# Centring in the one-pass float format, a leaky rectifier on ScalarE, and new orders of work on every engine

**Profile.** One profiled execution on the slowest core, in us unless ns is written; L12 is line 12 of the kernel. 1 busy time (PEld: TensorE's weight loads), 2 busy tenths in 40 slices (PEclk: granted clock), 3 DMA queues, 4 the chain that ended last, 5 costly groups with the idle time before them and its releaser, 6 DMA issues.

```text
span 121.0 us, 1848 instructions; the slowest of 8 cores (117.5 to 121.0 us)
## 1 busy us (share of the span) xinstructions
PE 109.3 (90%) x636; PEld 90.5 (75%) x636; DVE 94.8 (78%) x274; ACT 76.9 (63%) x170; POOL 10.6 (9%) x19
## 2 busy tenths in 40 slices
PE   5954999999999999999899999999999999977770
PEld 2414949797888888898799998999996385566660
DVE  0468649749988998979976989889689847899982
ACT  0054237897699879797637787847563282889910
POOL 3042300300000000000000000000000420510300
PEclk9996579999999999999999999999999999999996
DMA  3998980000000000000000000000000000000065
GB/s 60 243 175 47 290 292 5 0 5 0 0 0 3 0 0 5 0 0 0 0 0 0 0 5 0 0 0 3 5 0 0 0 0 0 0 0 0 5 182 165
DMA packets 5336, 4.52 MB, mean 37 GB/s; under 512 B 336, under 2 KB 4816, under 8 KB 5328
## 3 DMA queue, kind: packets, MB, share of 16 engines
q1 hardware_dynamic: 4896, 3.93, 11.3%
q10 hardware_dynamic: 432, 0.48, 3.9%
HBM read 3.36 MB, written 1.05 MB: 36 GB/s over the span
## 4 chain that ended last, share of the span: by engine, by line
PE 71%; ACT 10%; DVE 9%; DMA 4%; SPq 1%; issue 1%; POOL 1%; DVEq 0%
PE ps_a L487 6%; PE ps_a L498 5%; PE ps_a L488 5%; PE ps_b L425 5%; DMA x_b<-in_x 4%; PE ps_b L498 4%; PE ps_b L488 4%; PE ps_b L487 4%; PE ps_a L534 3%; PE ps_b L534 3%; PE ps_a L425 3%; ACT gates_a L620 3%; PE ps_b L512 3%; PE ps_a L512 3%; PE ps_b L520 2%; PE ps_b L513 2%
## 5 line engine op out<-in xcount | busy, mean ns | idle before, releaser
L620 ACT ACTIVATE gates_a<-ps_a,bias 128x256 f32<-128x256 f32 (+2 forms) x39 | 19.9, 567 | 9.2 <-PE ps_a L520 6.9
L620 ACT ACTIVATE gates_b<-ps_b,bias 128x256 f32<-128x256 f32 (+2 forms) x39 | 19.6, 565 | 6.2 <-PE ps_b L520 6.0
L487 PE MATMUL ps_a<-h_hi_a,W_hi 128*128 128x256 f32 (+2 forms) x39 | 12.5, 334 | 0.6 <-DVE h_hi_a L805 0.6
L487 PE MATMUL ps_b<-h_hi_b,W_hi 128*128 128x256 f32 (+2 forms) x39 | 13.0, 346 | 0.0
L488 PE MATMUL ps_a<-h_hi_a,W_lo 128*128 128x256 f32 (+2 forms) x39 | 12.4, 329 | 0.0
L488 PE MATMUL ps_b<-h_hi_b,W_lo 128*128 128x256 f32 (+2 forms) x39 | 12.3, 329 | 0.0
L936 POOL TENSOR_TENSOR rstd_b<-var_b,neg_half 128x4 f32<-128x4 f32 x4 | 4.2, 1046 | 79.2 <-DVE var_b L695 79.2
L498 PE MATMUL ps_a<-h_lo_a,W_hi 128*128 128x256 f32 (+2 forms) x39 | 9.2, 332 | 0.0
L498 PE MATMUL ps_b<-h_lo_b,W_hi 128*128 128x256 f32 (+2 forms) x39 | 9.1, 330 | 0.0
L512 PE MATMUL ps_a<-t_hi_a,W_hi 128*128 128x256 f32 (+2 forms) x24 | 8.5, 359 | 0.0
L487 PEld LDWEIGHTS ps_a<-h_hi_a,W_hi 128*128 128x128 f32 x39 | 7.4, 189 | 1.4 <-DVE h_hi_a L805 0.9
(11 more groups left out here) (175 smaller groups left out, 263.4 us busy)
## 6 DMA issues: line engine op xcount, KB each, us to landing
x_b<-in_x SPq DMA_DIRECT2D x4, 128.0 KB, 3.8
x_a<-in_x SPq DMA_DIRECT2D x4, 128.0 KB, 5.1
xc_a<-in_lstm SPq DMA_DIRECT2D x1, 512.0 KB, 6.4
hT_a<-in_lstm SPq DMA_DIRECT2D x1, 512.0 KB, 7.2
xo_a<-in_lstm SPq DMA_DIRECT2D x1, 512.0 KB, 8.0
out_x<-xo_b SPq DMA_DIRECT2D x2, 192.0 KB, 2.4
out_x<-xo_a SPq DMA_DIRECT2D x2, 192.0 KB, 2.1
xo_b<-in_lstm SPq DMA_DIRECT2D x1, 256.0 KB, 4.8
```

Source lines behind the costliest of these rows:

```text
L487: mm(ps, W_hi[:, p - 1, 0, c], x_hi, start=True, stop=False)
L620: nc.scalar.activation(S.gate[scratch(k)][:, gate, 0:w], S.ps[b.bank][:, 0:w], ACT.Tanh, bias=bias[:, c:c + 1], scale=gate_scale(p, gate)) ...
```

**Starting point.**

| what | us |
|---|---|
| time, median of 2 runs (lowest, highest) | 124.03 (123.67, 124.39) |
| profiled execution: its time | 123.02 |
| its span on the slowest core | 121.0 |
| TensorE busy | 109.3 |
| VectorE busy | 94.8 |
| ScalarE busy | 76.9 |
| granted TensorE clock in the first eight fortieths of the span, tenths | 9 9 9 6 5 7 9 9 |

**Reference program.**

```
x: (128, 128, 128) = (batch, token, feature), adj: (128, 128)
h = max(layernorm(x), 0)
h = relu(adj @ (h @ Wg0 + bg0));  h = relu(adj @ (h @ Wg1 + bg1))
for p in 1..4:                       # LSTM over windows of p tokens, last state written back
    last = lstm(Wih[p-1], Whh[p-1], bias[p-1], h[:, :nw*p].reshape(-1, p, 128))
    h[:, arange(nw)*p + p - 1] = last
x = x + h
h = max(layernorm(x), 0)             # its 1/std is applied after the product with W
Wh = h @ W;  s1 = Wh @ a1;  s2 = Wh @ a2
e = s1[:, :, None] + s2[:, None, :]
e = where(e >= 0, e, 0.2 * e);  e = where(adj == 0, -inf, e)
x = x + softmax(e) @ Wh
```

**Change tried.** The centring product V reads the high and low parts of H, in fp32r, and a centring matrix in fp32r, in the place of H in fp32; the layout of its result is by token and then by batch. For this the last LSTM step of each stream also makes h and l ahead of V. The rectifier of all four halves is ScalarE's Prelu from PSUM, with s1 as its bias; VectorE then finds the negated maximum of each row; the first half is lowered by the bias of four exponentials, the second by one VectorE pass ahead of one exponential. VectorE's items W, add, leaky and max, and the small operations of u and v, are gone. All of the three long lists have a new order, from their first items on. The diff, cut to its core:

```diff
-HALVES_BY_VECTOR = [("A", 1), ("B", 1)]
+LOWERED_BY_VECTOR = [("A", 1), ("B", 1)]
...
 ORDERS = {
-    "tensor": """Bbias.2 BU.0 BU.1 BH.0 BH.1 Bbias.1 BM.0 BM.1 AU.0 BR.0 BR.1 AH.0 Bg.0 Bo.0 AM.0 AU.1 Bg.1 AH.1 AR.0
-        Bo.1 AM.1 Ag.0 Ao.0 AR.1 Bg.2 Ag.1 Bo.2 Ao.1 Bx.3 Bg.3 Bq.3 Ag.2 Ao.2 Bo.3 Ax.3 Ag.3 Aq.3
-        Bg.4 Bo.4 Ao.3 Bx.5 Bg.5 Bq.5 Bo.5 Ag.4 Ao.4 Bx.6 Ax.5 Ag.5 Aq.5 Bg.6 Bq.6 Ao.5 Bo.6 Ax.6
-        Ag.6 Aq.6 Bg.7 Bo.7 Ao.6 Bx.8 Bg.8 Bq.8 Bo.8 Ag.7 Ao.7 Bx.9 Ax.8 Bg.9 Bq.9 Bo.9 Ag.8 Aq.8
-        Ao.8 Bx.10 Ax.9 Bg.10 Bq.10 Ag.9 Aq.9 Bv.0 Ao.9 Bo.10 Ax.10 Bv.1 BT.0 BT.1 Ag.10 Aq.10 BV.0
-        Ao.10 BV.1 Av.0 BW.0 BW.1 AT.0 AT.1 AV.0 BS.0 BW.2 Av.1 AV.1 BS.1 AW.0 AW.1 AW.2 AS.0 BPT.0
-        AS.1 BPT.1 Bout.0 Bout.1 APT.0 Bout.2 APT.1 Aout.0 Aout.1 Aout.2""",
-    "scalar": """Bn.8 Bn.9 BU.0 BU.1 An.8 Bsplit.1 AU.0 BR.0 BR.1 An.9 Bg.0 Bsplit.2 Bo.0 AU.1 Bt.0 Bg.1 AR.0 Bo.1
-        Bt.1 Ag.0 Ao.0 AR.1 At.0 Bg.2 Ag.1 Bo.2 Bt.2 At.1 Ao.1 Bsplit.3 Bg.3 Bq.3 Ag.2 Ao.2 At.2
-        Bt.3 Bo.3 Bsplit.4 Ag.3 Aq.3 Bg.4 Bo.4 Bt.4 At.3 Ao.3 Bg.5 Bq.5 Bo.5 Ag.4 Bt.5 Ao.4 At.4
-        Ag.5 Aq.5 Bg.6 Bq.6 Ao.5 At.5 Bt.6 Bo.6 Ag.6 Aq.6 Bg.7 Bo.7 Bt.7 At.6 Ao.6 Bg.8 Bq.8 Bo.8
-        Ag.7 Bt.8 Ao.7 At.7 Bg.9 Bq.9 Bo.9 Ag.8 Aq.8 Bt.9 Ao.8 At.8 Bg.10 Bq.10 Ag.9 Aq.9 Ao.9 Bo.10
-        Bt.10 At.9 Ag.10 Aq.10 BV.0 BV.1 Ao.10 At.10 BW.0 BW.1 AV.0 BW.2 Bexp.0 AV.1 Blow.0 AW.0
-        AW.1 AW.2 Bexp.1 BPT.0 Aexp.0 Alow.0 BPT.1 Bout.0 Aexp.1 APT.0 APT.1""",
-    "vector": """Bn.0 Bn.1 Bn.2 Bn.4 Bn.3 Bn.5 Bn.8 Bn.9 An.0 An.1 Bbias.0 An.2 An.4 Bbias.3 By.0 By.1 BH.0 An.8 BH.1 An.3
-        Bbias.1 Bbias.2 BM.0 BM.1 An.5 Bsplit.1 An.9 Br.0 Br.1 AH.0 Bi.0 Bsplit.2 AM.0 Bw.0 Bh.0
-        AH.1 Bi.1 Ar.0 Bl.0 AM.1 Bw.1 Bh.1 Bl.1 Ai.0 Ar.1 Aw.0 Bi.2 Ah.0 Al.0 Ai.1 Bw.2 Bh.2 Bl.2
-        Aw.1 Ah.1 Al.1 Bsplit.3 Bi.3 Bf.3 Ai.2 Bc.3 Aw.2 Ah.2 Al.2 Bw.3 Bh.3 Bl.3 Af.3 Ai.3 Bi.4 Ac.3 Bw.4
-        Bh.4 Bl.4 Bsplit.4 Aw.3 Ah.3 Al.3 Bf.5 Bi.5 Bc.5 Ai.4 Aw.4 Bw.5 Ah.4 Al.4 Bh.5 Bl.5 Af.5 Ai.5 Bf.6
-        Ac.5 Bi.6 Bc.6 Aw.5 Ah.5 Al.5 Bw.6 Bh.6 Bl.6 Af.6 Ai.6 Bi.7 Ac.6 Bw.7 Bh.7 Bl.7 Aw.6 Ah.6
-        Al.6 Bi.8 Bf.8 Bc.8 Ai.7 Bw.8 Bh.8 Bl.8 Aw.7 Ah.7 Al.7 Bbias.4 Ay.0 Bi.9 Bf.9 Bc.9 Af.8 Ai.8 Bw.9
-        Ac.8 Bh.9 Bl.9 Ah.8 Aw.8 Al.8 Bf.10 Bi.10 Af.9 Bc.10 Ai.9 Ac.9 Bw.10 Ay.1 Aw.9 Ah.9 Al.9 BT.0
-        BT.1 Bm.0 Bm.1 Bm.2 Ai.10 Af.10 Bm.4 Ac.10 Bm.3 Bm.5 Aw.10 BW.0 AT.0 AT.1 BW.1 Am.0 Am.1
-        Btop.0 Am.4 Am.2 Am.3 Am.5 Badd.1 Bleaky.1 Bmax.0 AW.0 Btop.1 AW.1 Bsub.1 Atop.0 Aadd.1 AW.2
-        BW.2 Aleaky.1 Atop.1 Bout.0 Amax.0 Asub.1 Bout.1 Bout.2 Aout.0 Aout.1 Aout.2""",
+    "tensor": """BU.0 BU.1 BH.0 BH.1 Bbias.2 Bbias.1 BM.0 BM.1 AU.0 BR.0 AH.0 BR.1 AU.1 Bg.0 AM.0 Bo.0 AH.1
+        Bg.1 Bo.1 AR.0 AM.1 Ag.0 AR.1 Ao.0 Bg.2 Ag.1 Ao.1 Bo.2 Bx.3 Bg.3 Bq.3 Ag.2 Ao.2 Bo.3 Ax.3 Ag.3 Aq.3
+        Bg.4 Bo.4 Ao.3 Bx.5 Bg.5 Bq.5 Bo.5 Ag.4 Ao.4 Bx.6 Ax.5 Ag.5 Aq.5 Bg.6 Bq.6 Ao.5 Bo.6 Ax.6 Ag.6 Aq.6
+        Bg.7 Bo.7 Ao.6 Bx.8 Bg.8 Bq.8 Bo.8 Ag.7 Ao.7 Bx.9 Ax.8 Bg.9 Bq.9 Bo.9 Ag.8 Aq.8 Ao.8 Bx.10 Bg.10
+        Bq.10 Bo.10 Ax.9 Ag.9 Aq.9 Ao.9 Bv.0 Bv.1 BT.0 BT.1 Ax.10 Ag.10 Aq.10 Ao.10 BV.0 BV.1 Av.0 BW.0 BW.1
+        BW.2 AT.0 AT.1 AV.0 BS.0 BS.1 Av.1 AV.1 AW.0 AW.1 AW.2 BPT.0 BPT.1 AS.0 AS.1 Bout.0 Bout.1 Bout.2
+        APT.0 APT.1 Aout.0 Aout.1 Aout.2""",
+    "scalar": """Bn.8 Bn.9 BU.0 BU.1 An.8 Bsplit.1 AU.0 An.9 BR.0 Bsplit.2 AU.1 BR.1 Bg.0 Bo.0 Bt.0 Bsplit.3
+        Bg.1 Bo.1 AR.0 Bt.1 Ag.0 AR.1 Ao.0 At.0 Bg.2 Ag.1 Ao.1 Bo.2 Bt.2 At.1 Bg.3 Bq.3 Ag.2 Ao.2 At.2 Bt.3
+        Bo.3 Ag.3 Aq.3 Bg.4 Bo.4 Bt.4 At.3 Ao.3 Bg.5 Bq.5 Bo.5 Ag.4 Ao.4 Bt.5 At.4 Bsplit.4 Ag.5 Aq.5 Bg.6
+        Bq.6 Ao.5 At.5 Bt.6 Bo.6 Ag.6 Aq.6 Bg.7 Bo.7 Bt.7 Ao.6 At.6 Bg.8 Bq.8 Bo.8 Ag.7 Bt.8 Ao.7 At.7 Bg.9
+        Bq.9 Bo.9 Ag.8 Bt.9 Aq.8 Ao.8 At.8 Bg.10 Bq.10 Bo.10 Bt.10 Ag.9 Aq.9 Ao.9 At.9 Ag.10 Aq.10 Ao.10
+        BV.0 BV.1 At.10 BW.0 BW.1 BW.2 AV.0 Bleaky.0 Bleaky.1 AV.1 AW.0 Bexp.0 Bexp.1 AW.1 AW.2 BPT.0 BPT.1
+        Aleaky.0 Aleaky.1 Aexp.0 Bout.0 Aexp.1 APT.0 APT.1""",
+    "vector": """Bbias.0 Bn.0 Bn.1 Bn.2 Bn.4 Bn.3 Bn.5 Bn.8 Bn.9 An.0 An.1 An.2 An.4 Bbias.3 BH.0 An.8 BH.1
+        An.3 Bbias.1 Bbias.2 An.5 BM.0 BM.1 Bsplit.1 An.9 AH.0 Br.0 Br.1 AM.0 Bi.0 Bsplit.2 Bw.0 AH.1 Bh.0
+        Bl.0 Bi.1 Ar.0 AM.1 Bw.1 Bh.1 Bl.1 Ai.0 Ar.1 Aw.0 Ah.0 Bi.2 Al.0 Bsplit.3 Ai.1 Bw.2 Bh.2 Bl.2 Aw.1
+        Ah.1 By.0 Al.1 Bf.3 Bi.3 Bc.3 Ai.2 Aw.2 Ah.2 Al.2 Bw.3 Bh.3 Bl.3 Af.3 Ai.3 Bi.4 Ac.3 Bw.4 Bh.4 Bl.4
+        Aw.3 Ah.3 Al.3 Bf.5 Bi.5 Bc.5 Ay.0 Ai.4 Bw.5 Aw.4 Ah.4 Al.4 Bsplit.4 Bh.5 Bl.5 Af.5 Ai.5 Bf.6 Ac.5
+        Bi.6 Bc.6 Aw.5 Ah.5 Al.5 Bw.6 Bh.6 Bl.6 Af.6 Ai.6 Bi.7 Ac.6 Bw.7 Bh.7 Bl.7 Aw.6 Ah.6 Al.6 Bi.8 Bf.8
+        Bc.8 By.1 Bw.8 Bh.8 Ai.7 Bl.8 Aw.7 Ah.7 Bbias.4 Al.7 Bf.9 Bi.9 Bc.9 Af.8 Bw.9 Bh.9 Ai.8 Bl.9 Ac.8
+        Aw.8 Ah.8 Bf.10 Al.8 Bi.10 Bc.10 Ay.1 Bw.10 Bh.10 Af.9 Ai.9 Bl.10 Ac.9 BT.0 Aw.9 Ah.9 Bm.0 Al.9 BT.1
+        Bm.1 Bm.2 Bm.4 Ai.10 Bm.3 Af.10 Ac.10 Bm.5 Aw.10 Ah.10 Al.10 AT.0 AT.1 Am.0 Am.1 Am.4 Am.2 Btop.0
+        Am.3 Btop.1 Am.5 Bsub.1 Atop.0 Atop.1 Bout.0 Asub.1 Bout.1 Bout.2 Aout.0 Aout.1 Aout.2""",
     "pool": """Bn.6 Bn.7 An.6 An.7 Bm.6 Bm.7 Am.6 Am.7 Bout.0""",
     "sync": """Bout.0 Bout.1 Bout.2 Aout.0 Aout.1 Aout.2""",
...
-            last = {"R": "r", "S": "low"}.get(kind, kind)
-            if kind == "S" and (name, number) in HALVES_BY_VECTOR:
-                last, engine = "add", "dve"
...
-        half_centre = sb("half_centre", [P, P])
+        half_centre = sb("half_centre", [P, P], fp32r)
...
-            S.other = S.U
-            S.s1_rest, S.most, S.u, S.v = (sb(f"{n}_" + c, [P, GB]) for n in ("s1_rest", "most", "u", "v"))
+            S.minus_most = sb("minus_most_" + c, [P, GB])
...
+        def by_token(ps):
+
+            return ps[:, :].rearrange("p (t c) -> p t c", c=BB)
+
...
-                    mm(S.ps[b.bank][:, n * P:(n + 1) * P], S.xc[:, (k * BB + n) * P:(k * BB + n + 1) * P], ident[:, :],
+                    mm(by_token(S.ps[b.bank])[:, :, n], S.xc[:, (k * BB + n) * P:(k * BB + n + 1) * P], ident[:, :],
                        start=(n == 0), stop=False, is_transpose=True, skip_group_check=True)
             elif kind == "V":
                 b = block(item)
                 if first("tensor", "V") == ("AB"[S.s], item):
                     pe.wait_ge(centre_ready, 1)
                 if k == 0:
-                    pe.wait_ge(S.h_whole, NSTEP)
-                mm(by_batch(S.ps[b.bank][:, :], BB), half_centre[:, :], four_of(S.H, k).rearrange("q t c -> q c t"),
-                   start=False, stop=True, skip_group_check=True).then_inc(S.filled, 1)
+                    pe.wait_ge(S.h_hi_ready, NSTEP)
+                mm(by_token(S.ps[b.bank]), half_centre[:, :], four_of(S.h_hi, k), start=False, stop=False,
+                   skip_group_check=True)
+                if k == 0:
+                    pe.wait_ge(S.h_split, NSTEP)
+                mm(by_token(S.ps[b.bank]), half_centre[:, :], four_of(S.h_lo, k), start=False, stop=True,
+                   skip_group_check=True).then_inc(S.filled, 1)
...
-                    last = mm(S.ps[b.bank][:, (n - lo) * ONE:(n - lo + 1) * ONE], S.hT[:, n * P:(n + 1) * P],
+                    last = mm(S.ps[b.bank][:, (n - lo) * ONE:(n - lo + 1) * ONE], batch_of(S.hT, n),
...
-            elif kind in ("exp", "low"):
-
+            elif kind == "leaky":
                 b = S.block[f"S.{k}", k]
-                scale, shift, ready, to = ((1.0, S.u, S.u_ready, S.prob) if kind == "exp" else
-                                           (ALPHA, S.v, S.v_ready, S.other))
-                act.wait_ge(ready[k], 1)
+                wait_filled(act, S, b)
                 for n in range(k * BB, (k + 1) * BB):
-                    last = nc.scalar.activation(to[:, n * P:(n + 1) * P], S.ps[b.bank][:, (n - k * BB) * P:(n - k * BB + 1) * P],
-                                                ACT.Exp, bias=shift[:, n:n + 1], scale=scale)
-                if kind == "low":
-
-                    last.then_inc(S.emptied["act"], 1)
+                    last = nc.scalar.activation(S.prob[:, n * P:(n + 1) * P],
+                                                S.ps[b.bank][:, (n - k * BB) * P:(n - k * BB + 1) * P], ACT.Prelu,
+                                                bias=S.WhX[:, n, S1:S1 + 1], scale=1.0, alpha=ALPHA)
+                last.then_inc(S.emptied["act"], 1)
+            elif kind == "exp":
+
+                act.wait_ge(S.most_ready[k], 1)
+                for n in range(k * BB, (k + 1) * BB):
+                    c = slice(n * P, (n + 1) * P)
+                    last = nc.scalar.activation(S.prob[:, c], S.prob[:, c], ACT.Exp, bias=S.minus_most[:, n:n + 1],
+                                                scale=1.0)
+                last.then_inc(S.prob_ready[k], 1)
...
-                begins = first_of(f"h.{k}", f"w.{k}") if k < NSTEP - 1 else f"w.{k}"
+                begins = first_of(f"h.{k}", f"w.{k}")
...
-            elif kind == "W":
-
```

(59 more changed lines are left out.)

**Forecast.** TensorE was taken as full up to the tail, then ScalarE from V to the end. From 124.0 us, 2.4 for the tail and 1.0 for the beginning were subtracted, giving 120.6 us, range 118.2 to 122.6.

**After the run.** The edit saved 3.5% of the run time.

The changed kernel takes 119.09 us (117.51 to 120.06, median of 11 runs), the kernel before 123.36 us in the same comparison. The ratio is 0.965 with a 95% interval of 0.955 to 0.975: 4.3 us less.

What follows compares the result with a forecast made beforehand.

Steps and rivals of the forecast that it cites:

- 2.4 us for the tail: From V to the end: 3.2 us could go on ScalarE's path; with small waits left, 2.4 us was taken.
- 1.0 us for the beginning: At the kernel's start: U goes ahead of the late weights' product, for an estimated net gain of 1.0 us.
- nothing for the LSTM between them: Between the two ends: the LSTM keeps its work, so no gain was counted there.
- a wait for the normalised input: At the beginning: TensorE stands idle 3.19 us; with U first, U can start as soon as hn is there.
- the 1.3 us by which VectorE's statistics would start later: At the beginning: VectorE begins with the bias item, so 1.48 us of statistics start about 1.3 us later.
- A's last state up to 2 us sooner by V: Two of V's four halves precede A's last tanh, so A's last state comes up to 2 us sooner.
- V's saving: Centring product V on TensorE: 1.96 us per half falls to at most 0.80; four halves free 4.6 us.
- ScalarE setting the pace of the tail: From V to the end: ScalarE becomes full, its 15.9 us of work becoming 18.2, against 21.4 us that passed.
- VectorE's relief: In the tail: VectorE sheds some 6 us, which isn't on the path that sets the time.
- The rival: Tail, ScalarE: Prelu and Exp or Copy in different tables, four loads of 1.28 us, 125.7 us; chance 7 in 100.

**Why the prediction was right, and where its steps missed.**

**The forecast held in its sum, not in its parts, and that is luck.** 120.6 us was forecast (118.2 to 122.6, faster by over 2% at 0.70), and 119.09 us was measured against 123.36, a ratio of 0.965 or 4.3 us. The forecast took 2.4 us for the tail, 1.0 us for the beginning and nothing for the LSTM between them. With the changed kernel's lists put back to before's up to LSTM step 8, the ratio was 0.987: these early orders are worth 2.7 us, and the centring product V, the projection W, the softmax and the later orders together 1.6 us. Errors in opposite directions met.

**The main cause is the early orders, and in them one small product that stood at the head of TensorE's list.** In the kernel before, TensorE's product of the late weights came ahead of the first graph product U, and it waited for its transfer: 4.2 us on one core of the profile. The first U product started between 9.2 and 11.9 us, depending on when the core's late weights landed, and the metric is the slowest core; in the changed kernel it starts by 9.9 us on every core. With this one item put behind U and H, and nothing else changed, the kernel before went to 120.48 us, a ratio of 0.977 or 2.9 us. All of the early orders alone gave 120.00 us (0.979, 2.6 us), which is the same within the noise. In the changed kernel the gain of 2.7 us is not all in that product: between its slowest core and the slowest core of the kernel with the early orders undone, the start of U differs by 1.7 us and the stretch from there to A's last LSTM product by another 1.7 (80.5 and 82.2 us).

**The estimate of 1.0 us for the beginning was the step that failed.** Moving the late product alone brought nearly three times as much. The estimate read a single core, whose 3.19 us of idle time were labelled as a wait for the normalised input. The forecast took that label and subtracted the 1.3 us by which VectorE's statistics would start later. They did start later (5.78 us where it was 4.48), and the first U product still started at 9.87 us where that core had 11.32. The wait was for a transfer, whose landing differed by core, so the slowest core had more to gain than a typical one.

**The clock at the beginning was left out, and stays open in part.** On core 7 of the kernel before the granted clock was 0.63, 0.50 and 0.73 in the three stretches of 3 us from 9 to 18 us, where 0.50 is the lower level of 1.2 GHz; on core 2 it stayed at 1.00. From the first U product to A's last LSTM product core 7 took 83.5 us and core 2 82.1 us, so 1.4 us more were lost.

```profile
9.00:12.00 3.00, 1.12 (x5) 1.12 (x6) 2.69 (x15) 1.47 (x4) 0.74 (x1) 0.63 0.87 46
12.00:15.00 3.00, 3.00 (x16) 3.00 (x16) 2.20 (x12) 0.60 (x1) 1.01 (x1) 0.50 0.92 284
15.00:18.00 3.00, 3.00 (x10) 1.45 (x9) 1.11 (x3) 0.93 (x2) 0.00 (x0) 0.73 0.87 303
```

These are the busy times of core 7 of the kernel before by stretch; the granted clock is the third number from the end. The changed kernel's core 1, the slowest of its profile, dips too, with no wait for the late weights:

```profile
9.00:12.00 3.00, 2.13 (x11) 2.16 (x12) 2.93 (x19) 1.95 (x5) 0.63 (x1) 0.70 0.35 65
12.00:15.00 3.00, 3.00 (x11) 2.03 (x10) 1.13 (x7) 0.86 (x2) 1.01 (x1) 0.73 1.01 399
```

Three more of its cores do the same, and these four take 1.5 us longer to A's last LSTM product than the four that keep 1.00 (80.5 to 80.8 us for 78.9 to 79.0). They had waited 2.0 to 3.1 us ahead of the first U product, the others 1.7 to 2.7 us, so the length of that wait doesn't tell them apart. With the late product moved alone no core of the profile dipped. So part of that kernel's 2.9 us seems to be the clock's, and the changed kernel's profile doesn't show this part; what decides it wasn't tried.

**The LSTM was put at nothing, and gave some 3 us on a full-clock core.** The forecast had the LSTM keep its work. The work stays, but the stretch from the first U product to A's last LSTM product falls from 82.0 to 82.2 us to 80.3 to 80.8 with the early orders alone, and to 78.9 to 79.0 in the changed kernel (cores at full clock). The second step comes with the shorter V and with the later orders, in which B's first centring product no longer stands ahead of A's last gate; the two weren't tried apart in that kernel. The forecast did expect A's last state up to 2 us sooner by V.

**V's saving was there, and W took most of it back.** The forecast had V fall from 1.96 us to at most 0.80 us per half and 4.6 us saved in all. By the starts of neighbouring products it falls from 1.78 to between 0.46 and 0.55 us per half, 5.1 us in all. But the forecast took the new layout as free. V's result now lies by token and then batch, so the projection W loads its weights at a stride of 16 bytes: 326 ns a load where it was 191, and 3.97 us per stream where it was 1.95, 4.0 us given back. That left 1.1 us. With ScalarE's copy putting the result back by batch, W fell to 2.0 us, the time to 117.07 us, a ratio of 0.953 in the place of 0.965, and the spans of full-clock cores from between 115.2 and 115.9 us to between 113.2 and 113.4. V needed no new format for its part: with the kernel before reading H in its stored order, still in fp32, V took 1.0 us per half, W stayed packed, and the kernel gained 2.3 us (ratio 0.981). The Trainium skill (SBUF — State Buffer, Door 1: The DMA port swizzle) says that SBUF is read in lines of 16 bytes and that crossing to a new line with each access costs; the trace agrees for fp32, on both operands of TensorE: read at that stride, weights took 326 ns for 191 and a moving H 1.96 us for 1.0.

**ScalarE setting the pace of the tail was right only in its second half.** Its 18.2 us of work were forecast well (18.5 measured), but it waited for W: 0.59 and 0.51 us in B's projection, then for A's half. From A's last LSTM product to the last output the changed kernel takes 24.0 to 24.7 us, and the kernel before took 23.9. So the 2.4 us forecast there did not come; what V and the later orders gave lies ahead of A's last LSTM product, some 1.5 us on full-clock cores.

**The rectifier on ScalarE brought nothing that these runs can tell from nothing.** The forecast held VectorE's relief to be off the path; it was 4.2 us in the tail where some 6 were forecast. With the old softmax put back the changed kernel took 119.59 us against 119.09, and the ratios to before are 0.975 and 0.965 with overlapping intervals. The rival, that the new function would reload ScalarE's tables at 1.28 us each, didn't come: the changed kernel has one table load in all.

**The parts add up as far as their intervals tell.** The early orders alone give 2.6 us and the kernel without them 1.6, together 4.2 us for the measured 4.3.

**What to carry to other kernels.**

Read the first wait of the critical engine on every core, not on one: an item that waits for a transfer and isn't needed yet, at the head of an in-order list, holds back the cores whose transfer lands late, and the slowest core is the time. Before a layout is changed to speed up one product, price its reader: in fp32 a stride of 16 bytes doubled a product's time whether it sat on the moving side or on the weights. Where a copy stands between the two anyway, let the copy do the reordering; it took 0.62 us either way.

**What the runs showed of the hardware.**

- Weights of 128 x 128 in fp32 read at a stride of 16 bytes loaded in 326 ns, packed in 191; the products behind them came every 0.23 us for 0.11.
- A moving fp32 operand of 512 columns at that stride took 1.96 us per product, packed 1.0 us, while its result was written to PSUM at a stride of 512 bytes. The Trainium skill (SBUF — State Buffer, Door 1: The DMA port swizzle) says that any non-contiguous PSUM access slows matmuls significantly; here the write did not slow this fp32 product, which took what the packed fp32 product H takes (1.02 us).
- ScalarE read PSUM at a stride of 16 bytes in the reordering copy: 618 ns for 512 columns, against some 0.60 us packed.
- With the early orders alone the profiled run had all cores at a mean clock of 0.99 or more and a slowest span of 116.7 us; in the four timed runs at least one core stood at 0.977 to 0.986 and the slowest took 118.1 to 118.2 us. In the changed kernel's profile the cores that dipped between 9 and 15 us took 1.5 us longer to A's last LSTM product than those that kept 1.00, and its runs go from 117.51 us (no core below 0.985) to 120.06 (one core at 0.967). What decides whether a core dips wasn't tried.
